# Moving a mixer stage's constants, first dense weights and first input tiles into the last turn of the attention before it

### What does this kernel compute?

```python
h = _L0_tok_ref(x, mask, ...)
h = h + _L0_attn_ref(_layernorm(h), W_qkv, b_qkv, W_proj, b_proj)      # 8 heads of 192
h = h + _L0_ffn_ref(_layernorm(h), ...)
# inside _L0_ffn_ref:
    h = _ln(x, ln1_g, ln1_b)
    qkv = h @ in_w.T + in_b                                            # 12 heads of 16
    ...
    x = x + ctx @ out_w.T + out_b
    x = x + gelu(x @ mlp_w1 + mlp_b1) @ mlp_w2 + mlp_b2                # dense set 0
    xm = _ln(x, ln2_g, ln2_b)
    ...                                                                # experts: dense sets 1 to 4
```

### What does the change do?

- `load_ffn` loads dense set 0, the mixer's value and output biases and its output weights on SyncE's queue in attention's last turn, into the space of the Q and K weights, which nothing reads after the turn before. Dense set 1 is loaded at the end of that turn.
- Set 0 is split there (`H` on GpSimd, `G` on VectorE). In the second block the words `H:0.x` and `W:0.x` are gone and `H:1.x` stands first in GpSimd's list.
- The norm steps `Z0` to `Z12` go to the turn before the last ("*"), `Z13` to `Z15` to an earlier place of the last. The first unit is turned and split in the last turn (`Y0`, `Y1`); the words `X:0.0` and `X:0.1` are gone from the second block.
- SyncE no longer waits for the last store of the rows at the end of the first block; the load that reads them does.

```diff
-        TURN = """S0 +N0 +N1 S1 +N2 I0 V3 +N3 +N4 +N5 V4 I1 V5 T0 S2 +X0 S3 T1 I2 M0 R0 +Q0 I3 +Q1 -Z0 +Q2 +Q3 -Z1 +Q4 +Q5 -Z2 M1 R1 T2 T3 -Z3
-                  +B0 +Q6 +Q7 +B1 +Q8 +Q9 -Z4 +B2 +Q10 +Q11 +V0 +V1 -Z5 +V2 O0 -Z6 O1 -Z7 O2 O3 F0 M2 R2 -Z8 -Z9 +Q12 +B3 +Q13 +Q14 +B4 +Q15 +Q16
-                  +B5 +Q17 -Z10 M3 R3 -Z11 +Q18 +B6 +Q19 +Q20 +B7 +Q21 +Q22 +B8 +Q23 -Z12 -Z13 O4 -Z14 O5 O6 O7 -Z15 F1"""
+        TURN = """S0 +N0 +N1 S1 +N2 I0 V3 +N3 +N4 +N5 V4 I1 V5 T0 S2 +X0 -Z13 S3 T1 I2 -Z14 M0 R0 +Q0 I3 -H0 +Q1 *Z0 +Q2 +Q3 *Z1 +Q4 +Q5 *Z2 M1 R1 -Z15 -Y0 -Y1 -H1 T2 T3 *Z3
+                  +B0 +Q6 +Q7 +B1 +Q8 +Q9 *Z4 +B2 +Q10 +Q11 +V0 +V1 *Z5 +V2 -G0 O0 *Z6 O1 *Z7 O2 O3 F0 -H2 M2 R2 -G1 *Z8 *Z9 +Q12 +B3 +Q13 +Q14 +B4 +Q15 +Q16
+                  +B5 +Q17 *Z10 M3 R3 *Z11 +Q18 +B6 +Q19 +Q20 +B7 +Q21 +Q22 +B8 +Q23 *Z12 O4 O5 O6 -G2 O7 F1"""
...
             for turn in range(UNITS):
...
+                if Place.last:
+                    sp.wait_ge(ring_filled.sem, ring_filled.at(turn - 1, slot_in("Q", QK_SLOTS - 1, OTHERS)))
+                    load_ffn(sp, keep, dram, 0)
+                    for to, of in (("b_v", "b_mix_v"), ("b_out", "b_mix_out")):
+                        sp.dma_start(keep[to][:, :], dram[of].to_broadcast([P, D])).then_inc(keep["consts_loaded"], 16)
+                    sp.dma_start(keep["w_out"][:, :, :], dram["w_mix_out"].rearrange("p (s n) -> p s n", n=D)).then_inc(keep["consts_loaded"], 16)
+                move_v(turn, 0, slot_in("V", 2 * VCUTS - 1, kept))
+                if not Place.last:
+                    move_v(turn, 1, slot_in("V", VCUTS - 1, kept))
+                else:
+                    load_ffn(sp, keep, dram, 1)
                 store(turn)
-            sp.wait_ge(h1_stored, 16 * UNITS)
...
+def load_ffn(sp, keep, dram, f):
+    stage, stage2, loaded = keep["stage"], keep["stage2"], keep["stage_loaded"]
+    if f:
+        sp.wait_ge(keep["weights_lo"], 3 * f)
+    for half_rows in range(2):
+        sp.dma_start(stage[half_rows * TAIL:(half_rows + 1) * TAIL, 1, :], dram["w1"][f, MAIN:D, :]).then_inc(loaded, 16)
+    sp.dma_start(stage[:, 0, :], dram["w1"][f, 0:MAIN, :]).then_inc(loaded, 16)
+    sp.dma_start(stage2[:, :, :], dram["w2"][f].rearrange("(c p) n -> p c n", p=P)).then_inc(loaded, 16)
...
-            "pe": """X:0.0 X:0.1 Q:0.0 Q:0.1 Q:0.2 V:0.0 S:0 S:1 ...
+            "pe": """Q:0.0 Q:0.1 Q:0.2 V:0.0 S:0 S:1 ...
-            "dve": """N:0.3 X:0.0 X:0.1 N:1.0 N:1.1 Q:0.1 ... S:4 W:0.0 A:0 ... L:3 W:0.1 D:1 J:6 S:7 ... V:1.1 W:0.2 J:7 ... A:2 W:1.0 L:5
+            "dve": """N:0.3 N:1.0 N:1.1 Q:0.1 ... S:4 A:0 ... L:3 D:1 J:6 S:7 ... V:1.1 J:7 ... A:2 W:1.0 L:5
-            "pool": """H:0.0 Z:0 Z:1 H:0.1 H:0.2 Z:2 Z:3 Z:4 Z:5 Z:6 H:1.0 Z:7 DG:0.0 H:1.1 DG:0.1 DG:0.2 Z:8 H:1.2 Z:9 ...
+            "pool": """H:1.0 H:1.1 H:1.2 Z:0 Z:1 Z:2 Z:3 Z:4 Z:5 Z:6 Z:7 DG:0.0 DG:0.1 DG:0.2 Z:8 Z:9 ...
```

More of the change, by code:

```diff
@@ L86, in raw, with plan_of @@
     return hi.bitcast(F32)
-def plan_of(steps, slots_of, his_of, sources, more, first=(0, 0)):
+def plan_of(steps, slots_of, his_of, sources, kept, first=(0, 0)):
     found, (slot, hi), filled = [], first, {}
     for word in steps.split():
-        kind, i = word.strip("+-0123456789"), int("".join(c for c in word if c.isdigit()))
-        if word[0] != ("-" if more else "+"):
+        kind, i = word.strip("+-*0123456789"), int("".join(c for c in word if c.isdigit()))
+        if word[0].isalpha() or word[0] in kept:
             of = sources.get(kind)
@@ L110, in walk, with aligned @@
             do[kind](turn, *place)
+def aligned(offset):
+    return (offset + 31) // 32 * 32
 def event_of(slot):
@@ L172, with split_hi, split_lo @@
 MIX_UNIT = 4
+def split_hi(nc, keep, weights, part):
+    w1_hi, _, _, w2 = weights
+    stage, stage2, w1_half = keep["stage"], keep["stage2"], keep["w1_half"]
+    if part == 0:
+        made = nc.gpsimd.tensor_scalar(w1_hi[:, :], stage[:, 0, :], 1.0, 1.0, ALU.mult, ALU.mult)
+    elif part == 1:
+        made = nc.gpsimd.tensor_scalar(w1_half[:, :], stage[:, 1, :], keep["low_rows"][:, 0:1], 1.0, ALU.mult, ALU.mult)
+    else:
+        made = nc.gpsimd.tensor_scalar(w2[:, :, 0, :], stage2[:, :, :], 1.0, 1.0, ALU.mult, ALU.mult)
+    made.then_inc(keep["weights_hi"], 1)
+def split_lo(nc, keep, weights, part):
+    w1_hi, w1_lo, w1_stack, w2 = weights
+    stage, stage2, w1_half = keep["stage"], keep["stage2"], keep["w1_half"]
+    to, of, hi = ((w1_lo[:, :], stage[:, 0, :], w1_hi[:, :]), (w1_stack[:, :], stage[:, 1, :], w1_half[:, :]),
+                  (w2[:, :, 1, :], stage2[:, :, :], w2[:, :, 0, :]))[part]
+    nc.vector.tensor_tensor(to, of, raw(hi), ALU.subtract).then_inc(keep["weights_lo"], 1)
+def load_ffn(sp, keep, dram, f):
[6 more added lines that the diff above has]
+    sp.dma_start(stage2[:, :, :], dram["w2"][f].rearrange("(c p) n -> p c n", p=P)).then_inc(loaded, 16)
 def mixer_input(nc, steps, norm, hin, part, unit):
@@ L253, in attention @@
         OUTS = 4
-        SLOTS_OF = {"V": 1, "T": 1, "X": 2, "Q": 1}
+        SLOTS_OF = {"V": 1, "T": 1, "X": 2, "Q": 1, "Y": 1}
         HIS_OF = {"X": 2}
         WAY_IN = " ".join(f"A{i}" for i in range(EMBED_PARTS)) + " N0 N1 N2 N3 N4 N5 X0 W0 V0 V1 V2 Q0 Q1 " + " ".join(f"A{EMBED_PARTS + i} Q{2 + 2 * i} Q{3 + 2 * i}" for i in range(EMBED_PARTS)) + " Q20 Q21 Q22 Q23"
-        TURN = """S0 +N0 +N1 S1 +N2 I0 V3 +N3 +N4 +N5 V4 I1 V5 T0 S2 +X0 S3 T1 I2 M0 R0 +Q0 I3 +Q1 -Z0 +Q2 +Q3 -Z1 +Q4 +Q5 -Z2 M1 R1 T2 T3 -Z3
-                  +B0 +Q6 +Q7 +B1 +Q8 +Q9 -Z4 +B2 +Q10 +Q11 +V0 +V1 -Z5 +V2 O0 -Z6 O1 -Z7 O2 O3 F0 M2 R2 -Z8 -Z9 +Q12 +B3 +Q13 +Q14 +B4 +Q15 +Q16
-                  +B5 +Q17 -Z10 M3 R3 -Z11 +Q18 +B6 +Q19 +Q20 +B7 +Q21 +Q22 +B8 +Q23 -Z12 -Z13 O4 -Z14 O5 O6 O7 -Z15 F1"""
-        plan = lambda steps, more=True, first=(0, 0): plan_of(steps, SLOTS_OF, HIS_OF, {"M": "T", "V": "X", "Q": "X"}, more, first)
+        TURN = """S0 +N0 +N1 S1 +N2 I0 V3 +N3 +N4 +N5 V4 I1 V5 T0 S2 +X0 -Z13 S3 T1 I2 -Z14 M0 R0 +Q0 I3 -H0 +Q1 *Z0 +Q2 +Q3 *Z1 +Q4 +Q5 *Z2 M1 R1 -Z15 -Y0 -Y1 -H1 T2 T3 *Z3
+                  +B0 +Q6 +Q7 +B1 +Q8 +Q9 *Z4 +B2 +Q10 +Q11 +V0 +V1 *Z5 +V2 -G0 O0 *Z6 O1 *Z7 O2 O3 F0 -H2 M2 R2 -G1 *Z8 *Z9 +Q12 +B3 +Q13 +Q14 +B4 +Q15 +Q16
+                  +B5 +Q17 *Z10 M3 R3 *Z11 +Q18 +B6 +Q19 +Q20 +B7 +Q21 +Q22 +B8 +Q23 *Z12 O4 O5 O6 -G2 O7 F1"""
+        LAST, BEFORE_LAST, OTHERS = "-", "+*", "+"
+        plan = lambda steps, kept=OTHERS, first=(0, 0): plan_of(steps, SLOTS_OF, HIS_OF, {"M": "T", "V": "X", "Q": "X"}, kept, first)
         SLOTS_BEFORE = 2 + QK_SLOTS + VCUTS
@@ L340, in tail_lo_of @@
             return engine.tensor_tensor(stack[TAIL:P, :], stage[i][1], raw(stack[0:TAIL, :]), ALU.subtract)
-        last_v = lambda i, more: [slot for kind, n, slot, _, _ in plan(TURN, more)[0] if (kind, n) == ("V", i)][0]
+        slot_in = lambda of, i, kept: [slot for kind, n, slot, _, _ in plan(TURN, kept)[0] if (kind, n) == (of, i)][0]
         class Place:
@@ L361, in turns @@
             for turn in range(UNITS - 1):
-                walk(turn, plan(TURN)[0], do)
+                walk(turn, plan(TURN, BEFORE_LAST if turn == UNITS - 2 else OTHERS)[0], do)
             Place.last = True
-            walk(UNITS - 1, plan(TURN, False)[0], do)
+            walk(UNITS - 1, plan(TURN, LAST)[0], do)
         @block.sync
@@ L401, in _ @@
             for turn in range(UNITS):
[L402 to L406, removed]
+                Place.last = turn == UNITS - 1
+                kept = LAST if Place.last else OTHERS
+                if Place.last:
[7 more added lines that the diff above has]
+                    move_v(turn, 1, slot_in("V", VCUTS - 1, kept))
+                else:
+                    load_ffn(sp, keep, dram, 1)
                 store(turn)
-            sp.wait_ge(h1_stored, 16 * UNITS)
         @block.gpsimd
@@ L456, in normalise, with weight_his @@
                 last.then_inc(probs_ready.sem, 1)
-            turns({"I": normalise})
+            def weight_his(turn, part, slot, hi, source):
+                if part == 0:
+                    pool.wait_ge(keep["stage_loaded"], 64)
+                split_hi(nc, keep, keep["dense_weights"], part)
+            turns({"I": normalise, "H": weight_his})
         out_of = lambda b: ps_scores[:, b, :, :].rearrange("p j k -> p (j k)")[:, 0:D]
@@ L476, in transposes, with turn_mixer_rows @@
                     last.then_inc(ring_filled.sem, 1)
+            def turn_mixer_rows(turn, part, slot, hi, source):
+                slot_free(turn, slot)
+                pe.wait_ge(keep["norm"]["zn_ready"], 1)
+                zn = keep["norm"]["zn"]
+                for b in range(MIX_UNIT):
+                    last = nc.tensor.transpose(ring[:, bank(slot), b * P:(b + 1) * P], zn[:, b, part * P:(part + 1) * P], keep["ident"][:, :])
+                last.then_inc(ring_filled.sem, 1)
             def project_qk(turn, i, slot, hi, source):
@@ L561, in project_out @@
```

(93 more changed lines are left out.)

54 lines of the change are left out of this document (19 added, 35 removed).

### Where does the old version spend its time?

How to read it: one execution, slowest core, us unless ns; L and a number is a source line. 1 busy time by engine, 2 the same in 40 slices (tenths; PEclk the granted TensorE clock), 3 DMA queues, 4 the chain that set the end, 5 groups by cost and what they waited for, 6 DMA issues and landing times.

```text
span 874.1 us, 16507 instructions
## 1 busy us (share of the span) xinstructions
PE 792.7 (91%) x6000; PEld 716.2 (82%) x6000; DVE 534.2 (61%) x1404; ACT 475.8 (54%) x1292; POOL 275.1 (31%) x483
## 2 busy tenths in 40 slices
PE   0398999999999999998388799999989999999998
PEld 0298999999999999997367688888888898888987
DVE  4855545546454545426587688765677766775565
ACT  2155444444544454543078488997635575666654
POOL 6363020201111110202133745555376053070060
PEclk9989999999999999999699699999999999999999
DMA  8253333241413142333402002000040000100000
GB/s 254 90 118 73 73 82 74 72 84 55 93 55 86 34 109 47 73 82 73 137 1 64 2 1 65 1 20 2 15 124 8 1 19 3 35 0 1 18 2 18
DMA packets 37505, 47.32 MB, mean 54 GB/s; under 512 B 4721, under 2 KB 32497, under 8 KB 37425
## 3 DMA queue, kind: packets, MB, share of 16 engines
q1 hardware_dynamic: 34608, 42.03, 19.1%
q0 software_dynamic: 944, 2.16, 1.0%
q10 hardware_dynamic: 1872, 2.08, 0.9%
HBM read 30.53 MB, written 15.73 MB: 53 GB/s over the span
## 4 chain that ended last, share of the span: by engine, by line
PE 37%; DVE 5%; POOL 4%; DMA 2%; ACT 2%; issue 1%; SPq 0%; ACTq 0%; DVEq 0%; POOLq 0%
PE mix_ring L1320 11%; PE mix_scores L1335 7%; PE mix_scores L1336 3%; PE mix_ring L1262 2%; PE mix_ring L1211 2%; PE mix_ring L1233 2%; PE mix_ring L1274 2%; PE mix_scores L1200 1%; PE mix_ring L1173 1%; POOL mix_bias_part L1142 1%; DMA mix_stage<-in_w 1%; PE mix_ring L1224 1%; ACT mix_probs L1377 1%; POOL mix_bias_sum L1144 1%; DMA mix_w_out<-in_w_mix_out 1%
## 5 line engine op out<-in xcount | busy, mean ns | idle before, releaser
L454 POOL TENSOR_SCALAR attn_probs<-attn_probs,attn_inverse 128x128 f32<-128x128 f32 x128 | 47.8, 374 | 288.3 <-DVE attn_inverse L744 280.5
L1570 DVE TENSOR_TENSOR mix_hid_lo<-mix_gelu,mix_hid_hi 128x512 fp32r<-128x512 f32 x96 | 80.5, 840 | 68.2 <-ACT mix_hid_hi L1430 67.4
L1335 PE MATMUL mix_scores<-mix_w,mix_hid_hi 128*128 128x384 f32 x384 | 115.9, 359 | 0.4 <-DVE mix_hid_lo L1570 0.3
L1426 ACT ACTIVATE mix_gelu<-mix_ring,mix_b 128x512 f32<-128x512 f32 x96 | 65.7, 684 | 86.4 <-PE mix_ring L1320 79.6
L1336 PE MATMUL mix_scores<-mix_w,mix_hid_lo 128*128 128x192 f32 x384 | 96.5, 251 | 0.0
L1102 POOL TENSOR_SCALAR mix_probs<-mix_probs,mix_inverse 128x128 f32<-128x128 f32 x192 | 73.5, 403 | 65.9 <-DVE mix_inverse L1528 65.9
L613 ACT ACTIVATE attn_probs<-ps_scores,attn_neg_max 128x128 f32<-128x128 f32 x128 | 45.2, 366 | 77.8 <-DVE attn_neg_max L740 77.8
L1335 PEld LDWEIGHTS mix_scores<-mix_w,mix_hid_hi 128*128 128x128 f32 x384 | 72.2, 188 | 5.8 <-DVE mix_hid_lo L1570 1.6
L1336 PEld LDWEIGHTS mix_scores<-mix_w,mix_hid_lo 128*128 128x128 f32 x384 | 73.1, 190 | 3.3
L1377 ACT ACTIVATE mix_probs<-mix_scores,mix_neg_max 128x128 f32<-128x128 f32 x192 | 67.6, 389 | 1.9 <-DVE mix_neg_max L1520 1.8
L1142 POOL TENSOR_SCALAR mix_bias_part<-mix_b,mix_gates 128x192 f32<-128x192 f32 x64 | 38.4, 614 | 94.7 <-DVE mix_gates L1606 93.6
(11 more groups left out here) (292 smaller groups left out, 2373.7 us busy)
## 6 DMA issues: line engine op xcount, KB each, us to landing
v_rows<-attn_v_flat SPq DMA_DIRECT2D x16, 768.0 KB, 3.3
attn_v_rows<-v_rows SPq DMA_DIRECT2D x128, 96.0 KB, 3.7
mix_stage<-in_w SPq DMA_DIRECT2D x5, 576.0 KB, 5.8
mix_stage<-in_w SPq DMA_DIRECT2D x10, 192.0 KB, 3.2
mix_stage<-in_w SPq DMA_DIRECT2D x5, 384.0 KB, 4.3
attn_stage_main<-in_w_qkv SPq DMA_DIRECT2D x2, 768.0 KB, 6.8
h_rows<-hin SPq DMA_DIRECT2D x8, 192.0 KB, 2.0
mix_h<-h_rows SPq DMA_DIRECT2D x4, 384.0 KB, 4.9
```

The lines of the kernel that those rows point to most:

```text
L454: last = nc.gpsimd.tensor_scalar(probs[:, n, j, :], probs[:, n, j, :], inverse[:, n, j:j + 1], float(D) ** -0.5, ALU.mult, ALU.mult)
L1335: nc.tensor.matmul(ps_out[:, b, 0:2 * D], hid_hi[:, i % 3, tile], w2[:, c, :, :], start=c == 0, stop=False)
L1426: nc.scalar.activation(gelu[:, i % 2, :], ring[:, bank("L1", i), :], ACT.Gelu, bias=b1[:, f * HC + c:f * HC + c + 1]).then_inc(chunk_read, 1)
L1570: nc.vector.tensor_tensor(hid_lo[:, i % 3, :], gelu[:, i % 2, :], raw(hid_hi[:, i % 3, :]), ALU.subtract).then_inc(lo_ready, 1)
```

### How fast was the old version?

| | us |
|---|---|
| median of three runs | 874.78 |
| span of the profiled execution | 874.1 |
| TensorE matmul busy | 792.7 (91%) |
| VectorE busy | 534.2 (61%) |
| ScalarE busy | 475.8 (54%) |
| GpSimd busy | 275.1 (31%) |
| TensorE matmul share of the chain that ended last | 37% |

### What was expected?

The prediction took TensorE to bound the kernel before and after the change. Its terms, 14 us at the boundary of the blocks and 4.5 us at the second gap, summed to 18.5 us, giving 856 us, between 848 and 863.

### What happened to the run time?

Change in run time: -1.5%.

The changed kernel takes 861.38 us (median; 860.72 to 861.65), against 874.61 us for the kernel before: a ratio of 0.9847, 95% interval 0.9832 to 0.9861, or 13.2 us less. The two profiled executions, 874.1 and 859.6 us, lie 14.5 us apart. Up to the start of attention's last turn both agree: its first scores start at 388.18 and 388.17 us.

A forecast was written before the change was run, and what follows sets the result against it.

The forecast's parts named there:

- the boundary's term: Between attention's last projection and the mixer's first: removed idle time, residual step and clock together give 14 us.
- the second gap: TensorE at 470 to 500 us: 7.5 us idle for a softmax half behind set 1's load; 4.5 us gained.
- The first projection 13 to 13.5 us earlier, with attention's last turn unchanged: Mixer's start: projection starts near 422 us, 1 to 1.5 us after attention ends; the last turn keeps its length.
- The transposes' own time: Attention's last turn: moved transposes cost up to 1.8 us, but norm steps leave VectorE, so the turn counts as unchanged.
- VectorE's residual step beside the projection takes back 1 us: Mixer's start: VectorE's 2.24 us residual step now runs beside the first projection and may cost 1 us.
- Without the gap the clock gives about 2 us: After the boundary: TensorE's granted clock was 0.83 over 14 us; without the idle time, about 2 us gained.
- Of the 7.5 us of the second gap, 4 to 5 count: At 470 to 500 us: early set 1 removes the wait, but other waits take some; 4 to 5 us gained.
- The strongest way to a slower kernel: Attention's last turn: loads delay V's transfer and norm steps hold up row maxima, giving 880 us; chance of slower 0.03.

### Why was the prediction right in total and wrong in its parts?

The prediction was 856 us (848 to 863), a gain of 18.5 us; 861.38 us were measured, a gain of 13.2. The direction and the two places were right. The sizes of both parts were not, and their errors were of opposite sign: the boundary's term was 8.8 us too high, the second gap's 6.5 us too low. That the total lies inside the range is in part luck.

**Main cause of the gain.** Two idle stretches of TensorE went. At the boundary of the blocks it idled 2.95 and 10.05 us between attention's end and the mixer's first projection, and idles 1.32 us there now. And a 7.5 us wait for a softmax half, which stood behind the load of set 1 in GpSimd's list, is gone with the half clock that followed it. With the load and split of set 1 put back where they were, the kernel took 863.7 us beside 876.0 for the kernel before, 12.3 us less, and in its trace dense layer 1 began 11.2 us earlier than in the kernel before (462.50 against 473.68 us). Loading set 1 early was worth 8.4 us (864.4 against 855.95 us) with VectorE taking K and Q first, but only about 2 us (863.7 against 861.4, with intervals that overlap) in the order of the changed kernel, where its split slows VectorE's work at the boundary and the profiled execution ran at half clock behind it. The parts of the boundary's gain (the unit turned early, the constants, SyncE's dropped wait for the last store) were not priced one by one; with the constants alone loaded late again the kernel took 863.2 us, which is not clear of the changed kernel.

**The first projection 13 to 13.5 us earlier, with attention's last turn unchanged.** It started 10.3 us earlier. From attention's end to the projection it took 1.32 us, as expected. But attention's last turn grew by 3.2 us. The transposes of the first unit stand ahead of the turned softmax rows, and waited 2.56 us for the norm's last step, which VectorE reached only after the tails of the second mix. About 1.7 of the 3.2 us are the clock, which was 0.91 from 404 to 424 us; in three other profiled kernels with the same turn at a clock of 1.00 the growth was 1.5 us. With that one norm step moved ahead of VectorE's wait the turn ended 4.2 us sooner, 1.0 us before that of the kernel before, and the kernel took 855.35 us. The transposes' own time, which I counted at up to 1.8 us, fitted into idle time.

**VectorE's residual step beside the projection takes back 1 us.** This is the step that failed most at the boundary. I looked at TensorE's first wait and not at the one behind it. VectorE's list has the residual rows and the norm of unit 1 ahead of K and Q, and both grew, to 2.41 and 3.19 us from 1.25 us each, beside GpSimd's fills and its split of set 1. So TensorE idled 6.48 us before the first scores, where it had waited 1.31 us: 5.2 us lost. With K and Q first the wait was 2.27 us and the kernel took 855.95 us.

**Without the gap the clock gives about 2 us.** It gave them and took them back. The projections ran at a clock of 1.00 instead of 0.55 and were through in 3.57 instead of 6.02 us, so that the lead at the first scores was still 7.6 us (10.3 - 5.2 + 2.5). But behind the new 6.48 us of idle time TensorE was at half clock again for 13 us, and by the first matmul of dense layer 1 the lead was down to 5.2 us. That this is the clock's doing fits another profiled kernel, with set 1 late: there the clock was 0.94 instead of 0.79 from the first scores to dense layer 1, and the stretch took 29.4 instead of 32.5 us. So the boundary's term, 14 us, came to 5.2 in the changed kernel.

**Of the 7.5 us of the second gap, 4 to 5 count.** Too few. From the first matmul of dense layer 1 to the first of dense layer 2 the kernel before took 23.8 us and the changed one 12.8: 11.0 us less. Other waits took only 0.9 us there (TensorE is busy 29.07 of the 30 us from 470 to 500), and I had left out the half clock behind the gap (0.59 over the 11.45 us up to dense layer 2). The cause I gave was right: with the load late again 7.0 and 7.1 us of idle time came back. The stretch then grew by 7.7 and 7.8 us and not by 11.0, with a clock of 0.80 behind the gap.

5.2 + 11.0 - 1.7 us lost later makes the 14.5 us of the profiled pair. The strongest way to a slower kernel, loads that hold up the transfer of V, did not come about: TensorE's wait at the mix that reads V in the last turn was 1.55 us in the kernel before and 1.66 us in the changed one.

### What carries over to other kernels?

When a wait at a stage's start is to be removed, look up the next wait behind it first: the list of the engine that ended the old one says what it will do before it serves the next consumer. Work moved ahead onto an idle engine is not free if it slows the engine that then sets the pace; here the early split lengthened the next wait by 1.94 us. Two parts of a change that touch the same stretch can't be priced by undoing one alone; undo it once with and once without the collision, and look at the clock of the profiled runs before the difference is put down to the edit.

### What did the runs show of the hardware?

VectorE slows down beside wide GpSimd operations where both work on SBUF, the working memory that they share. Four 128x192 normalisations took 3.19 us beside GpSimd's 128x768 and 128x1152 splits and 1.25 us clear of them; four of the same shape took 2.41 us beside two fills of 0.74 us and 1.25 us when they started after these. K and Q, read from PSUM, the memory that TensorE writes, kept their 0.81 us beside the same split. The Trainium skill, page "SBUF — State Buffer", section "SBUF: two separate sides", says that VectorE's two-port operations and GpSimd share a pair of ports under an exclusive lock, so that the loser blocks for a whole instruction. The trace agrees as far as it goes: the first normalisation started 0.03 us after the first split and took 0.92 us, beside a split of 0.83 us, and the fourth, behind the last split, took 0.36 us.

The granted clock differs between executions of one kernel, and the time with it. With the split of set 1 behind the softmax halves, one execution took 854.54 us at a mean clock of 0.994, and three took 859.42 to 859.87 us at 0.982 to 0.986. In two profiled kernels that differ only in when set 1 is loaded, and whose first scores started at the same time (433.08 and 433.09 us, both after 4.54 us of idle TensorE), the clock from 436 to 450 us was 0.97 in one and 0.60 in the other, and dense layer 1 began at 462.50 and 466.02 us: 3.5 us apart. A difference of a few microseconds in a kernel with such a gap can therefore be the clock's.
